# Another order for the last tiles of an adaLN block: the last tile projected earlier, its output cut at column 208

**Profiler page.** How to read it: one execution, slowest core, us unless ns; L and a number is a source line. 1 busy time by engine, 2 the same in 40 slices (tenths; PEclk the granted TensorE clock), 3 DMA queues, 4 the chain that set the end, 5 groups by cost and what they waited for, 6 DMA issues and landing times.

```text
span 176.9 us, 2415 instructions
## 1 busy us (share of the span) xinstructions
PE 163.6 (92%) x836; PEld 125.0 (71%) x836; DVE 116.5 (66%) x268; ACT 78.4 (44%) x163; POOL 77.3 (44%) x99
## 2 busy tenths in 40 slices
PE   6778989899999999999998989989999999999990
PEld 2344648687566785565686878778998989899980
DVE  5924773659663457666597599897564657657683
ACT  3016565329934456257101681634541515347410
POOL 2345879801011267408962275969240222202232
PEclk9999999999999999999999999999999999999999
DMA  4999999999999999000000920000101010100104
GB/s 114 370 374 409 420 415 417 424 270 211 217 271 220 231 250 217 14 0 0 0 7 4 378 100 0 0 0 0 65 0 59 0 59 0 58 7 0 59 0 178
DMA packets 7051, 25.74 MB, mean 146 GB/s; under 512 B 1528, under 2 KB 1784, under 8 KB 4864
## 3 DMA queue, kind: packets, MB, share of 16 engines
q1 hardware_dynamic: 6032, 19.31, 28.5%
q0 software_dynamic: 864, 6.29, 17.2%
q10 hardware_dynamic: 144, 0.00, 0.0%
HBM read 23.47 MB, written 2.13 MB: 145 GB/s over the span
## 4 chain that ended last, share of the span: by engine, by line
PE 60%; DVE 18%; DMA 11%; POOL 5%; issue 2%; SPq 1%; ACT 1%; DVEq 0%; ACTq 0%
PE bank L948 18%; PE bank L1021 14%; DMA ring<-wmod_dram 4%; DVE sig L702 4%; PE bank L1000 4%; PE bank L1039 4%; PE bank L1037 4%; DMA ring<-wq_dram 4%; PE bank L1038 4%; POOL WQ L332 3%; PE bank L892 3%; PE bank L1058 3%; DMA ring<-rscr 3%; DVE x_sb L791 2%; PE bank L963 2%
## 5 line engine op out<-in xcount | busy, mean ns | idle before, releaser
L948 PE MATMUL bank<-HT,WQ 128*128 128x512 f32 x192 | 48.7, 401 | 2.3 <-ACT HT L426 1.4
L948 PEld LDWEIGHTS bank<-HT,WQ 128*128 128x128 f32 x192 | 34.9, 188 | 15.2 <-issue 3.7
L1021 PE MATMUL bank<-MW_hi,ql 128*128 128x512 f32 x64 | 25.0, 391 | 0.0
L426 ACT ACTIVATE bank<-bank,mods 128x128 f32<-128x128 f32 (+1 forms) x38 | 16.3, 477 | 18.6 <-PE bank L933 18.6
L672 DVE SCALAR_TENSOR_TENSOR sig<-bank,bqs,et 128x512 f32<-128x512 f32 x16 | 12.0, 750 | 16.6 <-ACT et L470 16.6
L468 ACT ACTIVATE et<-bank,bqs 128x512 f32<-128x512 f32 x16 | 11.0, 687 | 25.2 <-PE bank L948 25.2
L1037 PE MATMUL bank<-WQ,HT 128*128 128x328 f32 x64 | 21.2, 331 | 1.0 <-ACT bank L514 1.0
L1039 PE MATMUL bank<-WQ,HT 128*128 128x328 f32 x64 | 20.0, 313 | 0.0
L306 POOL TENSOR_SCALAR rs<-mv 128x1 f32<-128x1 f32 (+2 forms) x11 | 2.3, 212 | 34.9 <-DVE mv L613 34.9
L386 POOL TENSOR_TENSOR x_sb<-et,x_sb 128x512 f32<-128x512 f32 x7 | 9.1, 1297 | 15.8 <-DVE et L836 15.7
L355 POOL DMA_DIRECT2D wosum<-wo_dram x6 | 5.8, 1034 | 22.7 <-DMA wosum<-wo_dram 22.7
(11 more groups left out here) (139 smaller groups left out, 329.3 us busy)
## 6 DMA issues: line engine op xcount, KB each, us to landing
ring<-wmod_dram SPq DMA_DIRECT2D x6, 1024.0 KB, 9.9
wosum<-wo_dram POOLq DMA_DIRECT2D x6, 1024.0 KB, 11.3
x_sb<-x_dram SPq DMA_DIRECT2D x8, 256.0 KB, 7.2
wosum<-wo_dram SPq DMA_DIRECT2D x2, 1024.0 KB, 11.0
ring<-rscr SPq DMA_DIRECT2D x2, 1024.0 KB, 5.7
out_dram<-x_sb SPq DMA_DIRECT2D x7, 256.0 KB, 2.0
ring<-fw_dram SPq DMA_DIRECT2D x2, 655.0 KB, 15.7
ring<-wq_dram SPq DMA_DIRECT2D x2, 512.0 KB, 9.7
```

Of the source, the lines that this page charges most:

```text
L426: return act.activation(dst, src, ACT.Identity, bias=shift, scale=scale)
L948: ins = pe.matmul(ps_main[u % 2][:, :], WQ[:, w, h, k, :], HT[:, b, half, k, :], start=(half == 0 and k == 0 and w == 0), stop=(half == 1 ...
L1021: ins = pe.matmul(ps_main[t % 2][:, :], lhs, MW[w][:, h, :], start=(h == 0 and a == 0 and w == 0), stop=(h == HEADS - 1 and a == 1))
```

**Old kernel.**

| what | before |
|---|---|
| median time of 3 | 178.65 us (178.5 to 179.04) |
| profiled execution, its own time | 178.79 us |
| its span, first to last instruction | 176.9 us |
| TensorE busy | 163.6 us, 92% of the span |
| VectorE busy | 116.5 us, 66% |
| ScalarE busy | 78.4 us, 44% |
| granted TensorE clock in the loop | 1.00 (full) |
| projection of tile 6 on TensorE | 140.76 to 146.25 us |
| four transposes of a tile | 0.44 us |
| lora of one tile, six matmuls | 0.76 us |
| pace of FFN matmuls of 328 columns | 0.15 us each, 12 a half |
| pace of lora matmuls of 184 columns | 0.11 us each |
| normalising a tile on ScalarE (L444) | 815 ns, mean of 8 |
| TensorE idle between 160 and 172 us | 0.20 us |

**Reference program.**

```python
mod = (silu(c) @ wmod).reshape(2, 6, 1, 512); sa, ca, ga, sb, cb, gb = ...   # ga, gb kept at |g| >= 0.25
h = layernorm(x) * (1 + ca) + sa
q = elu(h @ Wq.T + bq) + 1                      # 8 of 32 heads are used
num = einsum('bshd,hde->bshe', q, M); den = einsum('bshd,hd->bsh', q, z) + 1e-6
x = x + ga * (repeat(num / den, 4 heads) @ Wo.T)
h = layernorm(x) * (1 + cb) + sb
base = h @ base_W.T + base_b                    # 512 columns
probs = softmax(h @ router_W.T + router_b)      # 15 logits, the best 8 are kept
w = sum of the kept probs by expert             # 8 experts
lora = einsum('bter,eor->bto', (h @ A) * w, Bm) * 2      # 8 experts of rank 16: 128 columns
x = x + gb * (base + lora)
```

**Change tried.** The last two steps of the loop are written out anew. Tile 7 is projected ahead of tile 4's FFN, and the FFNs, transposes and lora of tiles 4 to 7 are put in a new order on TensorE, VectorE and ScalarE. Tile 7's 656 columns are cut at 208 instead of 328, and the part with the expert columns (448) goes ahead of tile 6's base half; its output columns 208 to 512 are finished first, and its first 208 columns last. The two stores of tile 7 are issued by ScalarE instead of SyncE.

```diff
+FH_LAST = 208
+LAST_COLS = [slice(FH_LAST, HID), slice(0, FH_LAST)]
...
 # ScalarE, after steps 0 to 5
+            bias_init(4)
+            hw_hi(3)
+            ln2_tile(5)
+            ln2_apply(6)
+            bias_init(5)
+            route_exp(4)
+            ln2_tile(6)
+            ln2_apply(7)
+            bias_init(6)
+            route_exp(5)
+            hw_hi(4)
+            ln2_tile(7)
+            bias_init(7)
+            route_exp(6)
+            hw_hi(5)
+            route_exp(7)
+            hw_hi(6)
+            hw_hi(7)
+            for i, cols in enumerate(LAST_COLS):
+                act.wait_ge(res_last, i + 1)
+                act.dma_start(out_d[TILES - 1][:, cols], x_sb[:, TILES - 1, cols]).then_inc(out_in, 16)
...
 # VectorE, after steps 0 to 5
+            hw_lo(3)
+            attn_out(6)
+            stats(TILES + 6, 1, 6)
+            ln2_lo(5)
+            ffn_out(3)
+            attn_out(7)
+            stats(TILES + 7, 1, 7)
+            route_max(4)
+            route_weights(4)
+            ln2_lo(6)
+            route_max(5)
+            hw_lo(4)
+            route_weights(5)
+            ffn_out(4)
+            ln2_lo(7)
+            route_max(6)
+            hw_lo(5)
+            route_weights(6)
+            route_max(7)
+            ffn_out(5)
+            hw_lo(6)
+            route_weights(7)
+            hw_lo(7)
+            ffn_out(6)
+            last_out()
...
 # TensorE
+            def project_tile(s):
+
                 project(s, first)
...
+                if s == TILES - 2:
+                    hw_transpose(s - 3)
                 project(s, last[:2])
                 project(s, last[2:])
...
 # TensorE, after steps 0 to 5
-            ln2_transpose(TILES - 1)
-            ffn(TILES - 2, 1)
-            ffn(TILES - 2, 0)
-            hw_transpose(TILES - 3)
-            ffn(TILES - 1, 1)
-            lora(TILES - 3)
-            hw_transpose(TILES - 2)
-            ffn(TILES - 1, 0)
-            hw_transpose(TILES - 1)
-            lora(TILES - 2)
-            lora(TILES - 1)
+            project_tile(6)
+            ln2_transpose(5)
+            lora_tile(3)
+            project_tile(7)
+            ffn(4, 1)
+            ln2_transpose(6)
+            ffn(4, 0)
+            ffn(5, 1)
+            hw_transpose(4)
+            ln2_transpose(7)
+            ffn(5, 0)
+            lora_tile(4)
+            ffn(6, 1)
+            hw_transpose(5)
+            ffn(7, 1)
+            lora_tile(5)
+            hw_transpose(6)
+            ffn(6, 0)
+            hw_transpose(7)
+            lora_tile(6)
+            lora(7, LAST_COLS[0])
+            ffn(7, 0)
+            lora(7, LAST_COLS[1])
```

More of the change, by code:

```diff
@@ L39 @@
 FH = FW // 2
-FB = HID - FH
 EPS_DEN = 1e-6
@@ L164, in ffn_bank, with fh, ffn_cols @@
             return ps_main if t == TILES - 2 else ps_ffn[t % 2 if t < TILES - 2 else 0]
+        def fh(t):
+            return FH_LAST if t == TILES - 1 else FH
+        def ffn_cols(t, half):
+            return slice(fh(t), FW) if half else slice(0, fh(t))
         def ffn_et(t):
@@ L280, in _ @@
                 load(name)
[L281 to L287, removed]
+            for t in range(TILES - 1):
+                sp.wait_ge(res_ready, t + 1)
+                sp.dma_start(out_d[t], x_sb[:, t, :]).then_inc(out_in, 16)
             sp.wait_ge(out_in, 16 * (TILES + 1))
@@ L513, in bias_init @@
                 for half in (1, 0):
-                    act.activation(ffn_bank(t)[half][:, 0:FH], fbias[:, half * FH:(half + 1) * FH],
-                                   ACT.Copy).then_inc(bias_set, 1)
+                    cols = ffn_cols(t, half)
+                    act.activation(ffn_bank(t)[half][:, 0:cols.stop - cols.start], fbias[:, cols], ACT.Copy).then_inc(bias_set, 1)
             def route_exp(t):
                 act.wait_ge(rmax_ready, t + 1)
-                act.activation(sm[:, t % 2, 0, 0:NR], ffn_bank(t)[1][:, FB + ER:FB + ER + NR], ACT.Exp,
+                act.activation(sm[:, t % 2, 0, 0:NR], ffn_bank(t)[1][:, HID - fh(t) + ER:HID - fh(t) + ER + NR], ACT.Exp,
                                bias=sms[:, t % 2, 0, 0:1], accum_out=sms[:, t % 2, 0, 1:2]).then_inc(rexp_ready, 1)
@@ L549, in _ @@
                 mw_hi(h)
-            for s in range(TILES):
+            for s in range(TILES - 2):
                 if s == 0:
@@ L562, in _ @@
                     hw_hi(s - 3)
-                if s == TILES - 1:
-                    bias_init(TILES - 2)
+                ln2_apply(s)
+                if s >= 2:
                     route_exp(s - 2)
[L566 to L575, removed]
+            bias_init(4)
[19 more added lines that the diff above has]
+                act.dma_start(out_d[TILES - 1][:, cols], x_sb[:, TILES - 1, cols]).then_inc(out_in, 16)
         @block.vector
@@ L795, in route_max @@
                 dve.wait_ge(fr_done, t + 1)
-                dve.tensor_reduce(sms[:, t % 2, 0, 0:1], ffn_bank(t)[1][:, FB + ER:FB + ER + NR], AX.X, ALU.max,
+                dve.tensor_reduce(sms[:, t % 2, 0, 0:1], ffn_bank(t)[1][:, HID - fh(t) + ER:HID - fh(t) + ER + NR], AX.X, ALU.max,
                                   negate=True).then_inc(rmax_ready, 1)
@@ L814, in route_weights @@
                 dve.scalar_tensor_tensor(out=hw.rearrange("p (e r) -> p e r", e=E),
-                                         in0=ffn_bank(t)[1][:, FB:FB + ER].rearrange("p (e r) -> p e r", e=E),
+                                         in0=ffn_bank(t)[1][:, HID - fh(t):HID - fh(t) + ER].rearrange("p (e r) -> p e r", e=E),
                                          scalar=sms[:, t % 2, 0, 2:3], in1=w8.unsqueeze(2).broadcast_to([P, E, R]),
@@ L831, in ffn_out, with last_out @@
                     n = cols.stop - cols.start
[L832 to L841, removed]
+                    dve.tensor_tensor(tmp[:, cols], ffn_bank(t)[half][:, 0:n], gates[:, 1, b, cols], ALU.mult).then_inc(fg_ready, 1)
+            def last_out():
+                t = TILES - 1
+                for i, cols in enumerate(LAST_COLS):
+                    dve.wait_ge(l_done, TILES + i)
+                    src = ffn_bank(t)[1 - i][:, 0:cols.stop - cols.start]
+                    dve.tensor_tensor(src, src, gates[:, 1, t // TPB, cols], ALU.mult).then_inc(fg_ready, 1)
+                    dve.wait_ge(fg_ready, 2 * t + i + 1)
+                    dve.tensor_tensor(x_sb[:, t, cols], src, x_sb[:, t, cols], ALU.add).then_inc(res_last, 1)
+            for s in range(TILES - 2):
                 if s == 0:
@@ L848, in _ @@
                     recip_cols()
-                if s == TILES - 1:
-                    ln2_lo(s - 1)
                 if s >= 3:
                     hw_lo(s - 3)
-                if 1 <= s < TILES - 1:
+                if s >= 1:
                     ln2_lo(s - 1)
@@ L858, in _ @@
                     route_max(s - 2)
-                if s == TILES - 1:
-                    route_weights(s - 2)
                 if s >= 3:
                     ffn_out(s - 3)
-                if 2 <= s < TILES - 1:
+                if s >= 2:
                     route_weights(s - 2)
[L866 to L876, removed]
+            hw_lo(3)
[23 more added lines that the diff above has]
+            last_out()
         @block.tensor
@@ L1032, in ffn @@
                         pe.wait_ge(const, 8)
-                dst = ffn_bank(t)[half][:, 0:FH]
-                cols = slice(half * FH, (half + 1) * FH)
+                cols = ffn_cols(t, half)
+                dst = ffn_bank(t)[half][:, 0:cols.stop - cols.start]
                 pe.wait_ge(bias_set, 2 * t + 2 - half)
@@ L1049, in hw_transpose, with lora @@
                 pe.transpose(ps_mod[:, 0:P], hw, ident[:, :]).then_inc(hwT_done, 1)
-            def lora(t):
+            def lora(t, part):
                 pe.wait_ge(hwl_ready, t + 1)
@@ L1055, in lora, with lora_tile @@
                     pe.wait_ge(lbl_ready, 1)
[L1056 to L1060, removed]
+                dst = ffn_bank(t)[1 if part.start else 0][:, 0:part.stop - part.start]
+                for a, w in ((0, 0), (0, 1), (1, 0)):
+                    ins = pe.matmul(dst, hwT[:, t % 2, a, :], lbs[w][:, part], start=False, stop=True, skip_group_check=True)
+                if t == TILES - 1 or part.start:
+                    ins.then_inc(l_done, 1)
+            def lora_tile(t):
+                lora(t, slice(0, FH))
+                lora(t, slice(FH, HID))
             pe.wait_ge(const, 3)
@@ L1117, in _ @@
                     den(1, 1)
+                if s == TILES - 2:
+                    hw_transpose(s - 3)
                 project(s, last[:2])
                 project(s, last[2:])
+            for s in range(TILES - 2):
+                project_tile(s)
                 if s >= 1:
@@ L1128, in _ @@
                 if s >= 3:
-                    lora(s - 3)
-            ln2_transpose(TILES - 1)
-            ffn(TILES - 2, 1)
-            ffn(TILES - 2, 0)
-            hw_transpose(TILES - 3)
```

(10 more changed lines are left out.)

**Estimate beforehand.** The prediction took TensorE to bound the loop: four new waits sum to 2.9 us, less a net 0.8 us saved, making 2.1 us slower, 180.75 us, with a range of 179.1 to 181.7 us.

**After the run.** Slower: a run takes 1.4% more time than it did.

| what | before | changed |
|---|---|---|
| median time | 178.84 us | 181.03 us (180.48 to 181.61) |
| ratio to before, 95% interval | 1 | 1.0139 (1.0104 to 1.0175) |
| profiled execution, its own time | 178.79 us | 181.17 us |
| its span | 176.9 us | 179.4 us |
| start of projection 6 to the end of the last addition | 33.39 us | 36.71 us |

The changed kernel is slower by 1.4%. The 178.84 us are the median of four executions, the three of the table ahead of the change among them (178.65 us). The last line but two is the stretch in which the two kernels differ; it starts at the same time in both (140.59 and 140.57 us). It grew by 3.32 us, the end behind it shrank by 0.80 us, and together they give the 2.5 us of the spans. The granted clock is full in both, so it has no part in it.

What follows compares the result with a forecast made beforehand.

Steps and rivals of the forecast that it cites:

- TensorE bounds the stretch: In the loop where the change acts, TensorE is the bound: between 160 and 172 us it idles only 0.20 us.
- First wait: Mid-projection of tile 6, TensorE reaches tile 3's weight transpose at about 143.4 us, weights end at 143.97: 0.65 us with handover.
- Second wait: Tile 6 modulated after ffn(4, 0), then tile 7 normalised: 2.9 us against 1.9 us of TensorE work, so TensorE waits 1.0 us.
- Third wait: At tile 7's split operands: they end about 0.25 us after TensorE wants them.
- Fourth wait: After lora of tile 5, VectorE's ffn_out(5), hw_lo(6) and tile 7's weights take 2.8 us against TensorE's 1.9: waits 1.0 us.
- The saving behind the last matmul: At the loop's end, only 208 columns remain to be gated and added, about 0.75 us instead of 1.5: 0.75 us saved.
- the narrow matmuls: In tile 7's FFN, matmuls of 208 columns cost at least the 0.11 us of 184 columns: about 0.15 us more.
- then comes the store: After VectorE's last addition the store follows; no change in its time was given.

**Why the prediction was right.**

The main cause, stated outright: the new order makes TensorE, the engine that had been busy almost without a break, wait four times for VectorE and ScalarE, 3.34 us in all where it waited 0.20 us before. With three of these waits undone by moving three groups of instructions, and projection 7, the cut at 208 and the stores left as changed, the kernel took 178.11 us instead of 181.03 us, 0.6% under the kernel before where the changed kernel is 1.4% over it. (Its profile accounts for 0.4 us, 0.2%, of these 0.6%; the rest is open.)

Step by step:

- The prediction said that TensorE bounds the stretch and that a wait of it goes straight into the time. Right: each of three waits, undone by itself by another order of a few instructions, shortened the stretch from projection 6 to the last addition, by 0.71, 0.94 and 1.17 us, 2.82 us in sum, and all three together by 2.89 us. (Each of these figures is from one profile; of the times, the one with all three undone is clear of noise.)
- First wait, tile 3's weights asked for in mid-projection, forecast 0.65 us with the handover. It was 0.52 us, and 0.22 us more for the restart. VectorE finished the weights when it had before, at 143.95 us; TensorE, which had asked for them at 148.33 us, now did at 143.49 us. With the transpose a quarter of a projection later the wait was gone. The forecast took the end of the weights from the row and did not ask why they end so late: a subtraction of 15 columns among them took 0.82 us instead of 0.17 us, in both kernels, and ended 0.02 us after a residual addition on GpSimd. Without that the weights would, as an estimate, have ended near 143.30 us, in time; no run varied it.
- Second wait, tile 6 modulated only after both halves of tile 4's FFN, forecast 1.0 us. It was 1.18 us. The chain was right, but not quite its end: ScalarE's normalising of tile 7 (160.75 us) and VectorE's split of tile 6 (160.77 us) ended together, and the forecast had only the first.
- Third wait, tile 7's split operands, forecast 0.25 us without a sum; it was 0.31 us. No run undid it by itself.
- Fourth wait, tile 7's weights queued on VectorE behind the output of tile 5, forecast 1.0 us "somewhat more if GpSimd's residual addition holds VectorE up". It was 1.33 us. Of the forecast's 0.72 + 0.23 + 1.87 us only the last is in the rows that it names; from start to start the three measured 0.67, 0.20 and 2.29 us, so the growth is all in the weights, and GpSimd was the reason: a subtraction of 15 columns took 0.61 us instead of 0.17 us and ended 0.03 us after GpSimd's addition. With the weights moved ahead it took 0.17 us, and the wait was 0.17 us. The Trainium skill, "SBUF — State Buffer", section "Who interferes with whom", says that a VectorE instruction with two SBUF inputs contends with a GpSimd instruction that reads SBUF; the trace agrees, with the 0.44 us above.
- The saving behind the last matmul, forecast 0.75 us, was 0.65 us (1.49 us before, 0.84 us after), and the narrow matmuls cost 0.12 us where 0.15 us were forecast. With the cut put back to 328 the time was 181.49 us, not apart from 181.03 us within the noise, and the stretch 0.15 us longer: the cut was not the loss, and by the profile a small gain.

Two terms were missing from the sum, and they nearly cancel. The first is the restart: behind a wait the first matmul took 0.33 us where the stream has 0.11 us, and 0.47 us where it has 0.20 us; 0.71 us in all, beyond the 0.19 us of the kernel before. The Trainium skill, "TensorE: Matmul & The Clock Gate", section "Step-by-step: what each phase is for", explains that in a stream the drain of one matmul overlaps the fill of the next and that an isolated matmul can't hide it; the trace agrees in that each of the four places lost 0.19 to 0.27 us, but it does not show the drain by itself. The second is the end: the prediction let the store follow as before ("then comes the store"), but from the last addition to the end of the span it was 2.12 us instead of 2.92 us. The new issuing engine is not the reason: with the stores issued by SyncE again it was 2.21 us. In the kernel before, tile 6's residual addition ended only 0.31 us ahead of the last addition, and its store made the last one start 0.6 us late; in the new order 0.96 us lie between. That this spacing is the cause is argued from the times and was not varied.

So the forecast of 2.1 us is near the 2.2 us between the medians (2.5 us by the ratio and by the spans) partly by luck: waits and restarts grew by 3.14 + 0.71 us against 2.9 us, and the end gave 0.8 us back, which no term had. The four places were right, and so were the chains in outline; the runs show for three of the waits that they cost the time.

**What to carry to other kernels.**

When a busy engine's order is changed, list for each of its instructions what must have ended on the other engines, and count the work that lies between: the two longest waits here had 1.9 us of TensorE's work over chains of 3.10 and 3.25 us, and moving one 1.8 us block or one group of small VectorE instructions gave 0.94 and 1.17 us back. A long block that is brought forward, as projection 7 was, no longer covers the chains behind it; that is read from the order and was not varied. Count a wait of TensorE with its restart, here about 0.2 us each, and look in the old trace for instructions that are late already: their delay costs nothing until somebody waits for them.

**What the runs showed of the hardware that was not expected.**

The first matmul or transposes behind a wait cost 0.19 to 0.27 us over their place in a stream, by the modelled ends of the profile, so that four waits of 3.34 us cost 4.24 us; with the wait of 0.52 us removed the stretch was 0.71 us shorter. And a VectorE subtraction of 128x15, 0.17 us by itself, was held for 0.44 and 0.65 us by a GpSimd addition of 128x512, until 0.03 and 0.02 us after its end; the longer of the two holds was there in the kernel before and cost TensorE nothing until the new order asked for the result sooner.
